# A quarter of the source scores gathered by rows instead of built from one-hot products

## The chip, the cores and the metric

One core of one Trainium2 chip runs the whole program. The metric is the time of one execution on the device, in microseconds (us); the kernel before took 2948.41 us (median of 3 runs, 2946.06 to 2952.38).

## What is computed

Four graph layers over 3125 nodes of width 512 and 53,125 edges (`src`, `dst`, sorted by `dst`), each layer on a normalised copy of x and added back to x:

```
h = relu(layernorm(x)); x += relu(segment_sum((h @ W)[src] * edge_weight, dst))           # layer 0
h = relu(layernorm(x)); x += relu(GCN(h): segment_sum(norm * (h @ W.T + b)[src], dst))    # layer 1
h = relu(layernorm(x)); x += relu((h + segment_sum(h[src], dst)) @ W1 + b1) @ W2 + b2     # layer 2
h = relu(layernorm(x))                                                                    # layer 3, 8 heads of 64
  Wx = h @ Ws[head] + Wb[head]
  s  = leaky_relu(Wx[dst] @ a_w[head, :64] + Wx[src] @ a_w[head, 64:] + a_b[head])
  alpha = softmax of s over the edges of one dst
  x[:, head] += segment_sum(alpha * Wx[src], dst)
```

The change lies in layer 3, in how the term `Wx[src] @ a_w[head, 64:]` reaches the edges. It depends on the source node alone, so the kernel first makes a table of 3125 x 8 numbers (`score_table`), and then needs row `src[e]` of it for every edge e.

## The kernel before, in words

Nodes lie in 25 tiles of 125. The edges are cut into 440 steps (`STEPS`) of up to 128 edges that all belong to one tile of targets. Four stages follow one another: layer 0, by steps; layers 1 and 2, as products with dense blocks of edge counts; a score stage; layer 3's weighted sums, by steps again. In layer 0 and in the last stage GpSimd (POOL) gathers the 128 source rows of each step (2 KB each) from a table in DRAM with one indirect DMA, into a ring of 11 buffers (`ring`), and TensorE (PE) multiplies them with a one-hot matrix into the targets' sums.

The score stage is where the change is. It fills two arrays, edge by step by head: `te`, the targets' part, and `ue`, the sources' part.

- Sources: for a group k of 8 steps (`UG`; there are 55 groups, `NG`), SP loads the edges' source digits, broadcast over partitions (`load_src`), and DVE makes a one-hot matrix of them (`src_hot`, line 1381). For each pair of steps (`source_product`, line 2156) PE multiplies the one-hots with `u3`, a table of three bf16 parts of the scores, 28 node columns by 8 heads, with penalties of -1e30 in it; that is 6 matmuls a pair. DVE's maximum over the 28 columns (`source_max`, line 1432) picks the right one into `ue`.
- Targets: SP loads `dst_places` (`load_dst`), ACT makes one-hots of a group (`dst_hot`, lines 1736 and 1740), PE multiplies them with the tile's own table (line 2140, one small matmul a step), and DVE adds the three parts (line 1417) into `te`.
- Scores: 440 steps are four blocks of 110 (`RB` blocks of `RS`). When a block's `ue` and `te` are there, PE adds and turns it (`edge_scores`, lines 2171 and 2172), DVE scans it for the softmax' maximum (lines 1440 to 1450), and PE turns it back (`turn_scores`, lines 2196 and 2197) for ACT's exponentials. `SCORES_FROM` says after which source group PE does this for blocks 0 to 2; block 3 comes last (`last_scores`).

The order on each engine is the order in which the program is written. PE's loop runs over source pairs (`PAIRS` = 4 a group); after pair n it does the target steps up to `targets_till(n)`, so the 440 targets are spread evenly over the pairs. Buffers that couple the engines: four slots of loaded digits (`NB`), three of one-hots, four PSUM banks of source products (line 2152 waits for `u_sum`).

GpSimd has no work of its own while the source products begin. In its program stand, after the gathers of layer 0: waits for `x_kept`, for all loads of source digits (`sp_in`) and for the last rows of the table; then 25 early gathers of layer 3's rows (line 2292), 8 more once all one-hots are made, then those into the ring (line 2313). Each gather of any of them is one instruction on the queue of POOL.

`ue` lies in `big` from column 2048 on. Its second half shares its place with weights `w3`, which the last products of rows (line 2088) still read when the stage begins; `pj_out` counts those.

Of the kernel before, what the change touches and what calls it, by code (L numbers as in the profile page):

```python
# [26 lines left out]
def build(nc, x_in, src_in, dst_in, w_in, W0_in, W1_in, b1_in, G1_in, g1_in, G2_in, g2_in,  # L27
          Ws_in, Wb_in, aw_in, ab_in, out):
    N, D = x_in.shape
    E = src_in.shape[0]  # L30
    H, _, DP = Ws_in.shape
    TN = 125
    TILES = N // TN
# [26 lines left out]
    RB = 4  # L60
    RS = STEPS // RB
    KB = D // 128
# [12 lines left out]
    UG = 8  # L75
    NG = STEPS // UG
# [5 lines left out]
    PAIRS = UG // 2  # L82
# [1 line left out]
    TCS = STEPS // TC  # L84
    TH = TILES * H

    NP = NG
    NB = 4
    BLOCKS = 7
    BLOCK_ENDS = [TILES * (b + 1) // BLOCKS for b in range(BLOCKS)]  # L90
    LAGS = ((8, "turned"), (10, "first"), (12, "turned_y"), (14, "second"), (18, "turned_h"), (20, "scores"), (23, "rows"))
    SCORES_FROM = (18, 30, 45)
    SLOPE = 0.2
    XQ = TILES // 5
    LOADED = 8
# [41 lines left out]
    with ctx:  # L137
# [3 lines left out]
        def signal(name):  # L141
            return ctx.enter_context(nc.semaphore(name))

        V, A, P, G, S = nc.vector, nc.scalar, nc.tensor, nc.gpsimd, nc.sync
# [7 lines left out]
        src_digits = nc.dram_tensor("src_digits", (3, STEPS, CE), BF16, kind="Internal").ap()  # L152
        kept_x = nc.dram_tensor("kept_x", (TILES, TN, D), F32, kind="Internal").ap()
        score_table = nc.dram_tensor("score_table", (N, H), F32, kind="Internal").ap()
# [16 lines left out]
        src_t = sb("src_t", [CE, STEPS], I32)  # L171
# [298 lines left out]
        u_st = [signal(f"u_st{n}") for n in range(2)]  # L470
# [3 lines left out]
        far_ok = signal("far_ok")  # L474
        dp_ok, sp_ok = signal("dp_ok"), signal("sp_ok")
        te_mm, te_sum = signal("te_mm"), signal("te_sum")
        u_mm, u_sum = signal("u_mm"), signal("u_sum")
        cont_ok, cont_rep = signal("cont_ok"), signal("cont_rep")
        sc_mm, sc_z = signal("sc_mm"), signal("sc_z")
# [78 lines left out]

        def pair_step(n):

            return 2 * n

        def pairs_till(i):
            return sum(pair_step(n) < i for n in range(NP * PAIRS))

# [1227 lines left out]
        def tensor_program():  # L1793
# [366 lines left out]
            def edge_scores(b, half, part):  # L2160

                if half == part == 0:
                    P.wait_ge(pj_out, 3 * TILES)
                    P.wait_ge(te_sum, te_chunks(b))
                    P.wait_ge(u_sum, pairs_till((b + 1) * RS))
                h0 = half * 4
                if b and part == 0:
                    P.wait_ge(alpha_ok, 2 * b + half - 1)
                for j in (2 * part, 2 * part + 1):
                    to = bank[6 + half][0:RS, j * CE:(j + 1) * CE]  # L2170
                    P.matmul(to, ue[:, b * RS:(b + 1) * RS, h0 + j], ident[:, :], start=True, stop=False)
                    last = P.matmul(to, te[:, b * RS:(b + 1) * RS, h0 + j], ident[:, :], start=False, stop=True)
                if part:
                    last.then_inc(sc_mm, 1)

            def last_scores():

                P.wait_ge(pj_out, 3 * TILES)
                P.wait_ge(te_sum, TCS)
                P.wait_ge(alpha_ok, 2 * (RB - 1))  # L2180
                at = [bank[6 + h // 4][0:RS, h % 4 * CE:(h % 4 + 1) * CE] for h in range(H)]
                for h in range(H):
                    P.matmul(at[h], te[:, (RB - 1) * RS:STEPS, h], ident[:, :], start=(h % 4 == 0), stop=False, skip_group_check=True)
                P.wait_ge(u_sum, NP * PAIRS)
                for h in range(H):
                    last = P.matmul(at[h], ue[:, (RB - 1) * RS:STEPS, h], ident[:, :], start=False, stop=True, skip_group_check=True)
                    if h % 4 == 3:
                        last.then_inc(sc_mm, 1)
# [58 lines left out]
        def gpsimd_program():  # L2247
            def gather_first():
                for i in range(STEPS):
                    if i == GATHER_AT:  # L2250
                        G.wait_ge(group_steps, 3)
                        for b in range(BRB):
                            G.indirect_dma_start(
                                out=group_rows[b].bitcast(I32), out_offset=None, in_=edge_rows[:, :],
                                in_offset=bass.IndirectOffsetOnAxis(ap=gchunk[:, b:b + 1], axis=0)).then_inc(rows_in, 16)
                    if i >= RING:
                        G.wait_ge(stepped, step_value(i - RING))
                    G.indirect_dma_start(  # L2258
                        out=ring[:, i % RING, :], out_offset=None, in_=table[0][:, :],
                        in_offset=bass.IndirectOffsetOnAxis(ap=src_t[:, i:i + 1], axis=0)).then_inc(got[i % RING], 16)  # L2260
# [19 lines left out]
            for n in range(TILES - 3, TILES):  # L2280
                wait_stored(G, TABLE_N + n)
            gather_first()


            G.wait_ge(x_kept, 32 * TILES)
# [31 lines left out]
        def sync_program():  # L2317
# [151 lines left out]
                            .to_broadcast([128, GW])).then_inc(slot_in[k % NB], 16)  # L2469

            def load_src(k):
                if k >= NB:
                    S.wait_ge(sp_ok, k - NB + 1)
                for a, (p0, p1) in enumerate(((0, SPL), (SPL, SA), (SA, SK))):
                    S.dma_start(sp[k % NB][p0:p1], src_digits[a, k * UG:(k + 1) * UG, :].rearrange("(a i) e -> a (i e)", a=1)
                                .to_broadcast([p1 - p0, GW])).then_inc(sp_in[k % NB], 16)


# [96 lines left out]
```

## Time and profile before

| | |
|---|---|
| median of the runs | 2948.41 us |
| the profiled execution's own time | 2952.38 us |
| its span | 2951.1 us |
| mean granted TensorE clock | 0.933 |
| score stage, from the first to the last matmul of line 2156 | 2059.7 to 2321.6 us of the span |
| PE busy, DVE busy, POOL busy | 2508.8, 1854.8, 872.3 us |

The profile's times are microseconds from the start of the span. A line such as `L2156 PE MATMUL` names the source line, the engine and the operation; `out<-in` are the program's names. PE is the matmul side of TensorE, PEld its loading of weights. "idle before <-x" is time in which the engine stood idle just ahead of the instruction, and x is what ended it; "issue" and "remote" mean that nothing the profile shows was waited for.

### The profile page before, as it was taken

Reading aid. Unit: us, or ns where it says so; the run is one execution under the profiler, and the core shown is the slowest. Engines: PE = TensorE matmul, PEld = TensorE weight load, DVE = VectorE, ACT = ScalarE, POOL = GpSimd, SP = SyncE. Lnnn points to the kernel's source line nnn. Section 1 sums busy time; section 2 is a strip of 40 time slices with the busy share of each in tenths; the row PEclk is TensorE's granted clock in tenths of the full one; section 3 lists DMA queues with packets and bytes.
Section 4 is the critical chain, followed back from the end, with each engine's and each line's share of the span. In section 5 each row is a group of like instructions: output and inputs, shape, how many; then the busy total and the mean of one; then the engine's idle time right before and its main releaser. Section 6 shows DMA issues by size and latency. Waiting matters only on the chain.

```text
span 2951.1 us, 39280 instructions
## 1 busy us (share of the span) xinstructions
PE 2508.8 (85%) x10397; PEld 1450.1 (49%) x10397; DVE 1854.8 (63%) x4953; ACT 568.5 (19%) x946; POOL 872.3 (30%) x900
## 2 busy tenths in 40 slices
PE   7888988877887777999989999997898588888777
PEld 5534443433444444666555555664787433333332
DVE  7765667586588885657333443334786387776666
ACT  4533310000055553000000000001555100000000
POOL 0366666666400000000000000000002466666665
PEclk9899999898888888999999999998999699999999
DMA  6686655666422112334711121112644466676665
GB/s 164 178 241 175 181 166 167 172 168 179 117 75 86 54 54 65 94 110 112 200 43 57 57 57 54 53 32 61 152 120 138 125 193 202 204 230 189 192 189 167
DMA packets 152926, 389.06 MB, mean 132 GB/s; under 512 B 40735, under 2 KB 42136, under 8 KB 152737
## 3 DMA queue, kind: packets, MB, share of 16 engines
q0 software_dynamic: 71040, 232.25, 27.6%
q1 hardware_dynamic: 81014, 153.03, 18.4%
q8 instruction: 117, 1.92, 0.3%
q10 hardware_dynamic: 683, 1.28, 0.2%
q14 instruction: 72, 0.59, 0.1%
HBM read 333.73 MB, written 52.72 MB: 131 GB/s over the span
## 4 chain that ended last, share of the span: by engine, by line
PE 53%; DVE 23%; issue 10%; DMA 7%; another core or an unknown queue 3%; POOL 2%; ACT 1%; SPq 1%; ACTq 0%; DVEq 0%
PE banks L1841 17%; PE banks L1979 15%; PE banks L1807 7%; DVE spare L1031 4%; PE banks L2156 4%; DVE spare L1030 3%; DMA ring<-edge_counts 3%; PE banks L1971 3%; DMA ring<-table,src_t 2%; POOL ring L2313 2%; DVE sel L1104 2%; PE banks L1796 1%; DVE ring L1583 1%; DVE rstd L884 1%
## 5 line engine op out<-in xcount | busy, mean ns | idle before, releaser
L1841 PE MATMUL banks<-ring,sel 128*125 128x512 f32 x1682 | 891.4, 658 | 160.5 <-issue 116.1
L1841 PEld LDWEIGHTS banks<-ring,sel 128*125 128x125 f32 x1682 | 287.0, 199 | 476.7 <-issue 473.4
L2258 POOL DMA_INDIRECT ring<-table,src_t x440 | 436.8, 993 | 250.5 <-issue 107.7
L2292 POOL DMA_INDIRECT x<-table,src_t x25 | 25.1, 1005 | 1493.1 <-DMA x<-src_digits 1478.4
L2313 POOL DMA_INDIRECT ring<-table,src_t x401 | 386.5, 964 | 227.9 <-PE banks L1845 98.4
L1979 PE MATMUL banks<-acc,ring 125*125 125x512 f16 x1900 | 437.9, 381 | 7.0 <-issue 7.0
L1971 PE MATMUL banks<-spare 128*125 128x325 f16 x1080 | 276.0, 370 | 73.2 <-DVE spare L1031 24.2
L1979 PEld LDWEIGHTS banks<-acc,ring 125*125 125x125 f16 x1900 | 256.9, 137 | 160.4 <-issue 27.2
L1583 DVE TENSOR_TENSOR ring<-ring,banks 128x512 f32<-128x512 f32 x388 | 255.7, 682 | 122.3 <-DMA ring<-table,src_t 99.2
L1971 PEld LDWEIGHTS banks<-spare 128*125 128x125 f16 x1080 | 152.2, 147 | 197.2 <-issue 194.7
L1031 DVE TENSOR_SCALAR spare<-node_scores,flags 128x650 f16<-128x650 f16 x540 | 207.7, 385 | 0.0
L2156 PE MATMUL banks<-bias_bc,spare 123*128 123x224 bf16 x1320 | 165.3, 268 | 28.3 <-issue 15.2
L1807 PE MATMUL banks<-wh,hTh 128*125 128x512 f32 x300 | 137.0, 457 | 58.7 <-DVE hTl L900 22.4
L1030 DVE TENSOR_SCALAR spare<-node_scores,den 128x125 f16<-128x125 f16 x540 | 138.7, 257 | 62.1 <-PE banks L1971 56.8
L1432 DVE TENSOR_REDUCE big<-banks 128x16 f32<-128x448 f32 x220 | 131.4, 618 | 69.6 <-PE banks L2156 57.5
L1979 PE MATMUL banks<-acc,sel 125*125 125x512 f16 x600 | 140.6, 379 | 0.0
L1104 DVE TENSOR_SCALAR sel<-node_iota,dl_t,w_t 128x125 f32<-128x125 f32 x440 | 136.2, 358 | 1.4 <-issue 0.4
L2156 PEld LDWEIGHTS banks<-bias_bc,spare 123*128 123x128 bf16 x1320 | 119.0, 101 | 35.0 <-issue 27.0
L1807 PE MATMUL banks<-wh,hTl 128*125 128x512 f32 x300 | 126.6, 422 | 0.0
L1807 PE MATMUL banks<-wl,hTh 128*125 128x512 f32 x300 | 126.5, 422 | 0.0
L1663 ACT CAST big<-banks 125x650 f16<-125x650 f32 x125 | 90.5, 724 | 173.7 <-PE banks L1971 173.5
L1681 ACT ACTIVATE spare<-banks 125x512 f32<-125x512 f32 x25 | 14.9, 597 | 564.0 <-PE banks L1979 564.0
(408 smaller groups left out, 2970.9 us busy)
## 6 DMA issues: line engine op xcount, KB each, us to landing
ring<-edge_counts SPq DMA_DIRECT2D x38, 683.6 KB
edge_counts<-big SPq DMA_DIRECT2D x25, 683.6 KB
ring<-table,src_t POOLq DMA_INDIRECT x841
sel<-edge_counts SPq DMA_DIRECT2D x12, 683.6 KB
acc<-dst_places SPq DMA_DIRECT2D x28, 256.0 KB
x<-dst_places SPq DMA_DIRECT2D x27, 256.0 KB
acc<-src_digits SPq DMA_DIRECT2D x28, 224.0 KB
x<-src_digits SPq DMA_DIRECT2D x27, 224.0 KB
```

Source lines behind the costliest of these rows:

```text
L1030: V.tensor_scalar(out=low_hot[j % HOTS], in0=low_names, scalar1=low_t[:, j:j + 1], scalar2=None, op0=ALU.is_equal).then_inc(hot_ok, 1)
L1031: V.tensor_scalar(out=key_hot[j % HOTS], in0=key_names, scalar1=key_t[:, j:j + 1], scalar2=None, op0=ALU.is_equal).then_inc(hot_ok, 1)
L1104: V.tensor_scalar(out=sel[:, i % SELS, :], in0=node_iota[:, :], scalar1=dl_t[:, i:i + 1], scalar2=w_t[:, i:i + 1], op0=ALU.is_equal, op1=A ...
L1432: V.tensor_reduce(ue[:, pair_step(n):pair_step(n) + 2, :], bank[2 + n % 4][:, 0:2 * CTH].rearrange("p (i t h) -> p i h t", i=2, h=H), axis ...
L1583: V.tensor_tensor(slot, slot, weights[:, :, None].to_broadcast([CE, H, DP]), ALU.mult).then_inc(scaled, 1)
L1807: last = P.matmul(to, a[:, q, k, :], b[:, k, :], start=(k == 0 and n == 0), stop=(k == KB - 1 and n == 2))
L1841: last = P.matmul(to, sel[:, n % SELS, :], rows, start=False, stop=True, skip_group_check=True)
L1971: last = P.matmul(to, low_hot[j % HOTS], key_hot[j % HOTS][:, h * HALF_W:(h + 1) * HALF_W], start=False, stop=True, skip_group_check=True)
L1979: last = P.matmul(to[0:TN, :], counts_at(n, s), acc16[0:TN, s, half * D:(half + 1) * D], start=(s == half == 0), stop=(s == TILES - 1 and ...
L2156: last = P.matmul(bank[2 + n % 4][:, i * CTH:(i + 1) * CTH], sp_hot[k % 3][0:SK, j * CE:(j + 1) * CE], u3[0:SK, part, :], start=(part == 0 ...
L2258: G.indirect_dma_start(out=ring[:, i % RING, :], out_offset=None, in_=table[0][:, :], in_offset=bass.IndirectOffsetOnAxis(ap=src_t[:, i:i ...
L2313: G.indirect_dma_start(out=rows_at(i), out_offset=None, in_=table[1][:, :], in_offset=bass.IndirectOffsetOnAxis(ap=src_t[:, i:i + 1], axis ...
```

## The change

Every fourth group of 8 steps (k = 3, 7, ..., 51; 13 groups, 104 steps) is no longer computed by products. GpSimd gathers its scores directly: one indirect DMA a step takes 128 rows of 32 bytes from `score_table` into `ue`. The other 42 groups keep their products, and all of the machinery that counts source groups counts 42 (`NP`) now; the target steps, still 440, are spread over 168 pairs instead of 220. The gathers stand on POOL ahead of the wait for `x_kept`. The first 64 wait for the stored table (`u_st`) and for `g2_z`; the last 40 (groups 35 to 51) wait for `pj_out` as well, since their place is that of `w3`. PE's `edge_scores` wait for the gathers of their block (`got_u`, one semaphore a block). `SCORES_FROM` is put in source groups of the new count.

```diff
--- before.py
+++ after.py
@@ -84,12 +84,15 @@
     TCS = STEPS // TC
     TH = TILES * H
 
-    NP = NG
+    PRODUCTS = [k for k in range(NG) if k % 4 != 3]
+    GATHERED = [k for k in range(NG) if k % 4 == 3]
+    NP = len(PRODUCTS)
+    W3_GROUP = next(k for k in GATHERED if (k + 1) * UG * H > KB * D)
     NB = 4
     BLOCKS = 7
     BLOCK_ENDS = [TILES * (b + 1) // BLOCKS for b in range(BLOCKS)]
     LAGS = ((8, "turned"), (10, "first"), (12, "turned_y"), (14, "second"), (18, "turned_h"), (20, "scores"), (23, "rows"))
-    SCORES_FROM = (18, 30, 45)
+    SCORES_FROM = (13, 23, 34)
     SLOPE = 0.2
     XQ = TILES // 5
     LOADED = 8
@@ -474,6 +477,7 @@
         far_ok = signal("far_ok")
         dp_ok, sp_ok = signal("dp_ok"), signal("sp_ok")
         te_mm, te_sum = signal("te_mm"), signal("te_sum")
+        got_u = [signal(f"got_u{n}") for n in range(RB)]
         u_mm, u_sum = signal("u_mm"), signal("u_sum")
         cont_ok, cont_rep = signal("cont_ok"), signal("cont_rep")
         sc_mm, sc_z = signal("sc_mm"), signal("sc_z")
@@ -558,7 +562,7 @@
 
         def pair_step(n):
 
-            return 2 * n
+            return PRODUCTS[n // PAIRS] * UG + 2 * (n % PAIRS)
 
         def pairs_till(i):
             return sum(pair_step(n) < i for n in range(NP * PAIRS))
@@ -2163,6 +2167,7 @@
                     P.wait_ge(pj_out, 3 * TILES)
                     P.wait_ge(te_sum, te_chunks(b))
                     P.wait_ge(u_sum, pairs_till((b + 1) * RS))
+                    P.wait_ge(got_u[b], 16 * sum(i // RS == b for k in GATHERED for i in range(k * UG, (k + 1) * UG)))
                 h0 = half * 4
                 if b and part == 0:
                     P.wait_ge(alpha_ok, 2 * b + half - 1)
@@ -2182,6 +2187,7 @@
                 for h in range(H):
                     P.matmul(at[h], te[:, (RB - 1) * RS:STEPS, h], ident[:, :], start=(h % 4 == 0), stop=False, skip_group_check=True)
                 P.wait_ge(u_sum, NP * PAIRS)
+                P.wait_ge(got_u[RB - 1], 16 * sum(i // RS == RB - 1 for k in GATHERED for i in range(k * UG, (k + 1) * UG)))
                 for h in range(H):
                     last = P.matmul(at[h], ue[:, (RB - 1) * RS:STEPS, h], ident[:, :], start=False, stop=True, skip_group_check=True)
                     if h % 4 == 3:
@@ -2280,6 +2286,18 @@
             for n in range(TILES - 3, TILES):
                 wait_stored(G, TABLE_N + n)
             gather_first()
+
+
+            for q in range(2):
+                G.wait_ge(u_st[q], 16 * len(range(q, TILES, 2)))
+            G.wait_ge(g2_z, TILES)
+            for k in GATHERED:
+                if k == W3_GROUP:
+                    G.wait_ge(pj_out, 3 * TILES)
+                for i in range(k * UG, (k + 1) * UG):
+                    G.indirect_dma_start(
+                        out=ue[:, i, :], out_offset=None, in_=score_table[:, :],
+                        in_offset=bass.IndirectOffsetOnAxis(ap=src_t[:, i:i + 1], axis=0)).then_inc(got_u[i // RS], 16)
 
 
             G.wait_ge(x_kept, 32 * TILES)
@@ -2469,10 +2487,11 @@
                             .to_broadcast([128, GW])).then_inc(slot_in[k % NB], 16)
 
             def load_src(k):
+                g = PRODUCTS[k]
                 if k >= NB:
                     S.wait_ge(sp_ok, k - NB + 1)
                 for a, (p0, p1) in enumerate(((0, SPL), (SPL, SA), (SA, SK))):
-                    S.dma_start(sp[k % NB][p0:p1], src_digits[a, k * UG:(k + 1) * UG, :].rearrange("(a i) e -> a (i e)", a=1)
+                    S.dma_start(sp[k % NB][p0:p1], src_digits[a, g * UG:(g + 1) * UG, :].rearrange("(a i) e -> a (i e)", a=1)
                                 .to_broadcast([p1 - p0, GW])).then_inc(sp_in[k % NB], 16)
```

On POOL, before, between the gathers of layer 0 (line 2258) and those into the last stage's ring (line 2313); `table` holds rows of 512 numbers, `src_t` the indices:

```order
L2258 DMA ring<-table,src_t 128x512 x144
L2292 DMA x<-table,src_t 128x512 x21
L2292 DMA acc<-table,src_t 128x512 x4
L2292 DMA x<-table,src_t 128x512 x4
L2292 DMA acc<-table,src_t 128x512 x4
L2313 DMA ring<-table,src_t 128x512 x11
```

The same place in the changed program, where line 2264 was 2258, 2310 was 2292 and 2331 was 2313:

```order
L2264 DMA ring<-table,src_t 128x512 x144
L2298 DMA big<-score_table,src_t 128x8 x104
L2310 DMA x<-table,src_t 128x512 x21
L2310 DMA acc<-table,src_t 128x512 x4
L2310 DMA x<-table,src_t 128x512 x4
L2310 DMA acc<-table,src_t 128x512 x4
L2331 DMA ring<-table,src_t 128x512 x11
```

104 gathers are put in; nothing else moves on this engine.

On PE, before, the end of the score stage: the last source pairs (line 2156), the scores of block 3 (lines 2183 and 2186) and the turning of its edges (line 2213):

```order
L2140 MATMUL banks<-stage,spare 128x24
L2140 REGISTER_ALU
L2140 ISA
L2140 MATMUL banks<-stage,spare 128x24
L2156 MATMUL banks<-bias_bc,spare 128x224 x24
L2183 MATMUL banks<-ident,ring 110x128 x8
L2186 MATMUL banks<-ident,big 110x128 x8
L2213 MATMUL banks<-ident,edge 8x110 x8
```

The same place in the changed program (2160 was 2156, 2188 and 2192 were 2183 and 2186, 2202 and 2203 were 2196 and 2197):

```order
L2160 MATMUL banks<-bias_bc,spare 128x224 x24
L2202 MATMUL banks<-ident,acc 128x110
L2203 MATMUL banks<-zero,acc 128x110
L2202 MATMUL banks<-ident,acc 128x110
L2203 MATMUL banks<-zero,acc 128x110
L2202 MATMUL banks<-ident,acc 128x110
L2203 MATMUL banks<-zero,acc 128x110
L2202 MATMUL banks<-ident,acc 128x110
L2203 MATMUL banks<-zero,acc 128x110
L2188 MATMUL banks<-ident,ring 110x128 x8
L2192 MATMUL banks<-ident,big 110x128 x8
```

The second half of block 2 is turned after the last source pairs now; before, that turning stood two groups of pairs earlier.

## Rows read from the trace of the kernel before

**Rows 1.** cost groups, score stage: count | busy us, mean ns | idle before and its releasers

```profile
L2156 PE MATMUL banks<-bias_bc,spare 123*128 123x224 bf16 x1320 | 165.3, 268 | 28.3 <-issue 15.2 <-DVE big L1432 12.8
L1432 DVE TENSOR_REDUCE big<-banks 128x16 f32<-128x448 f32 x220 | 131.4, 618 | 69.6 <-PE banks L2156 57.5 <-remote 10.3
...
L2140 PE MATMUL banks<-stage,spare 126*128 x440 | 53.6, 180 | 24.8 <-issue 23.4
...
L1740 ACT ACTIVATE spare<-x,hot_bias,hot_scale 126x1024 bf16<-126x1024 bf16 x26 | 32.3, 1241 | 12.2 <-PE banks L2140 11.6
```

**Rows 2.** line 2156 by stretch: length, PE and PEld busy (count), PEclk, DMA share, GB/s

```profile
2059.20:2265.30 206.10, 145.45 (x1196) 106.38 (x1197) 0.96 0.49 131
2265.30:2276.50 11.20, 7.00 (x59) 4.90 (x57) 1.00 0.56 149
2276.50:2301.60 25.10, 4.36 (x15) 1.34 (x13) 0.57 0.68 196
```

**Rows 3.** line 2140 by stretch, same columns

```profile
2059.20:2265.30 206.10, 49.27 (x405) 40.14 (x405) 0.96 0.49 131
...
2276.50:2301.60 25.10, 0.71 (x4) 0.50 (x5) 0.57 0.68 196
```

**Rows 4.** timeline of PE, score stage: start, busy us, what, count

```profile
2101.40 0.73 PE L2156 MATMUL banks<-bias_bc,spare 123*128 123x224 bf16 x6
2101.97 0.31 PE L2140 MATMUL banks<-stage,spare 126*128 x2
2102.22 0.74 PE L2156 MATMUL banks<-bias_bc,spare 123*128 123x224 bf16 x6
```

**Rows 5.** stretches, all work: length, PE, PEld, DVE, ACT, POOL busy, PEclk, share, GB/s

```profile
2059.20:2265.30 206.10, 183.16 (x1763) 167.62 (x1762) 163.45 (x298) 123.61 (x117) 0.00 (x0) 0.96 0.49 131
2265.30:2276.50 11.20, 9.35 (x93) 8.39 (x91) 7.93 (x14) 5.14 (x5) 8.91 (x8) 1.00 0.56 149
2276.50:2301.60 25.10, 4.76 (x19) 1.85 (x18) 1.64 (x3) 0.00 (x0) 16.23 (x17) 0.57 0.68 196
2301.60:2309.60 8.00, 7.87 (x59) 7.37 (x58) 2.78 (x5) 4.07 (x4) 3.29 (x4) 0.64 0.24 65
2309.60:2317.40 7.80, 0.00 (x0) 0.00 (x0) 1.24 (x3) 0.00 (x0) 4.29 (x5) 0.79 0.72 202
```

**Rows 6.** timeline of PE and POOL around 2281 us

```profile
2280.44 0.95 POOL L2292 DMA_INDIRECT x<-table,src_t  x1 [0.30 <-issue]
2280.55 0.10 PEld L2156 LDWEIGHTS banks<-bias_bc,spare 123*128 123x128 bf16 x1 [1.30 <-issue]
...
2281.70 0.95 POOL L2292 DMA_INDIRECT x<-table,src_t  x1 [0.30 <-issue]
2281.97 0.10 PEld L2156 LDWEIGHTS banks<-bias_bc,spare 123*128 123x128 bf16 x1 [0.60 <-issue]
```

**Rows 7.** timeline of POOL and ACT around 2300 us

```profile
2296.84 0.95 POOL L2292 DMA_INDIRECT acc<-table,src_t  x1 [0.30 <-issue]
...
2301.76 0.96 ACT L1762 ACTIVATE big<-banks 128x440 f32<-128x440 f32 x1 [31.25 <-remote]
```

**Rows 8.** stretches in layer 0 and the last stage, columns of rows 5

```profile
160.00:185.00 25.00, 22.57 (x61) 10.75 (x60) 17.07 (x54) 8.28 (x22) 17.65 (x18) 0.98 1.05 281
700.00:712.00 12.00, 7.22 (x15) 2.26 (x14) 6.58 (x23) 0.00 (x0) 8.95 (x11) 0.77 0.74 210
2616.00:2626.00 10.00, 7.82 (x22) 3.29 (x21) 6.96 (x13) 1.56 (x4) 6.63 (x7) 0.94 0.95 299
```

**Rows 9.** line 2292 on POOL: duration ns min/median/max, first and last start

```profile
L2292 POOL DMA_INDIRECT x<-table,src_t x25: 945/949/1862, 2265.3 to 2309.2; - x25
```

**Rows 10.** timeline of SP, first load of the stored score table

```profile
2046.82 0.34 SPq L2515 DMA_DIRECT2D sel<-score_table  x1
```

**Rows 11.** DMA queues, 2044 to 2047 us: packets, MB, share of 16 engines

```profile
q1 hardware_dynamic: 130, 0.00, 2.4%
```

**Rows 12.** DMA queues, 2265 to 2310 us

```profile
q0 software_dynamic: 2171, 7.12, 56.7%
```

## The prediction

> **What bounds the kernel now.** I read the cost groups of the score stage first, since all that the change touches lies there. They show PE as the engine that sets the pace: 1320 source matmuls and 440 target matmuls, with 12.8 us of waiting for DVE's maximum and the rest of the idle time put down to "issue"; DVE, in turn, waited 57.5 us for PE [rows 1]. Then the stage cut into stretches. In the first 206.1 us PE works through 1196 of the 1320 source matmuls, which is 199.3 of 220 pairs, and 405 of 440 targets [rows 2, 3]. So the stage runs at 1.03 us a pair, with PE busy for 183 of the 206 us, DVE for 163, ACT for 124 and POOL not at all [rows 5].
>
> The rest is the surprising part. At 2265.3 POOL begins its early gathers. For 11.2 us all goes on as before. From 2276.5 to 2301.6 it does not: in 25.1 us PE does 15 source and 4 target matmuls, DVE has 3 instructions, ACT none [rows 2, 3, 5]. The timeline of that stretch shows PE's weight loads 0.6 and 1.3 us apart, with "issue" in front of them, and POOL starting one gather each 1.25 us with only its 0.30 us of issue between them [rows 6]. POOL's last one of this burst starts at 2296.84 and ends at 2297.8; at 2301.76 ACT runs again after 31.25 us without work [rows 7]. In the 8 free us that follow PE is busy for 7.87, then POOL issues eight more, and for 7.8 us PE does nothing again [rows 5]. I call this the freeze. It comes with back-to-back gathers, and it hits engines that have nothing to do with them.
>
> **The change part by part.**
>
> - Source pairs. 13 of 55 groups go: 52 pairs, 312 matmuls, 52 maxima of DVE, 13 one-hots, 13 triples of loads. A pair's six matmuls hold PE for 0.57 us, from 2101.40 to the next target matmul at 2101.97 [rows 4]; at most they are worth 0.73 us, the busy time of the six. POOL's early burst begins when the last source digits have landed. In the new order that is with 20 of 168 pairs and some 43 targets to go, against 20.7 pairs and 35 targets before, so the end of the stage is as it was and the saving falls ahead of it: 199.3 less 148 is 51.3 pairs, times 0.57 is 29 us (37 at 0.73). DVE does not take PE's place: its 163 us of the 206 lose 52 x 0.618 = 32 us too [rows 1, 5]. ACT's two passes of a target group now have to fit in 1.31 groups for each source group: its 124 us of work go into about 177 us, so it stays behind PE. I take 29, from the row of the six in their own surroundings.
> - Turning of block 2. It now stands right behind the last pairs, and the scores of block 3 wait for its exponentials, one ACT instruction of 0.96 us [rows 7] with PE's turn before it. I take 2 us, between 0 and 4.
> - Waits on `got_u`. Block 0 is scored from the 14th source group of the new count on (`SCORES_FROM` 13). Its 24 gathers are among the first 24, block 1's among the first 52. If gathers run at 1.25 us they are long there; the wait costs nothing where nothing else holds the stage.
> - The gathers themselves. 104 instructions on POOL, the engine that had nothing to do here, so as work they are hidden. What is behind them on POOL is the wait for the last source digits, which came at 2265.3 before and comes after the last new gather in any case. Each is one indirect DMA of 128 rows as the early ones are, which took 949 ns [rows 9] plus 0.30 of issue [rows 6]. They wait for the stored score table; SP passes the same wait at 2046.82 [rows 10]. `pj_out`, for the last 40, is complete before the 65th. So POOL issues without a pause from 2047 to 2047 + 104 x 1.25 = 2177.
> - The freeze. An early burst of 1.25 us spacing froze the engines 11.2 us after its start and let them go 4.0 us after POOL's last instruction [rows 5, 7]. Applied here it runs from about 2060 (the engines issue less just before the stage, so a little later than 2058) to 2181: 121 us. PE's pace within it is (15 + 4) / 25.1 = 0.76 matmuls per us against (1196 + 405) / 206.1 = 7.77 [rows 2, 3], one tenth. So 0.9 x 121 = 109 us are lost. From below it is nothing, if rows of 32 bytes do not do what rows of 2 KB do.
>
> Which of the two ends? The question is whether the freeze comes from the bytes or from POOL's unbroken issuing. The bytes explain it badly. In layer 0, from 160 to 185, the DMA engines carried 281 GB/s at a share of 1.05 with 18 gathers among it, and PE was busy for 22.6 of 25 us; from 2616 to 2626 299 GB/s and 7.8 of 10 us. From 2276.5 to 2301.6 there were 196 GB/s at a share of 0.68, and PE stood [rows 5, 8]. The stretch from 700 to 712 in layer 0 is like the freeze in a mild form: 11 gathers in 12 us, 210 GB/s, and PE down to 7.2 busy us [rows 8]. What the bad stretches have in common is POOL without a pause, not traffic. A gather of 128 rows is the same instruction with the same number of rows whatever their length. That is why I take the upper end.
>
> The Trainium skill argues the other way. SBUF — State Buffer, section "Who interferes with whom", says that a DMA never contends with a compute engine, and that what looks like it is POOL kept from writing descriptors by DVE. By that rule the new gathers would be free and the time 2921. The trace does not agree with the first half of it: POOL ran at its usual 0.95 us and the others stood.
>
> The sum goes against the profiled execution's own 2952.4 us: minus 29, plus 2, plus 109 is 3034. That execution was 4.0 us above the median of the runs, so the forecast in terms of the median is 3030.
>
> **The rivals.**
>
> - Free gathers (faster). The 32-byte rows don't freeze anything. Then 2952.4 - 29 + 2 - 4 = 2921. For it: only 4 KB per gather are moved, and I have no row of a burst of small gathers; if the shared resource is filled by the data side of each gather, little is left of it. Against it: the comparison of stretches above. It decides as soon as the freeze costs less than 27 us, a quarter of what I give it.
> - Queues. The small rows crowd the DMA engines beside the loads of digits (share 0.49 [rows 5]) without stopping the engines. From below: 130 packets, most of them score rows being stored, took 2.4% of 16 engines for 3 us [rows 11], 1.15 us in all, 9 ns each; 128 of them are nothing. From above: a packet of the early gathers took 0.567 x 45 x 16 / 2171 = 188 ns [rows 12]; 128 of these are 1.5 us on each of 16 engines, more than POOL's 1.25. Then the gathers would get half of the engines at best, take 104 x 3 = 312 us, end at 2359 and hold block 3's scores, which would be due some 70 us earlier: 2921 + 70 = 2991. Between the two the time is about 2975. The Trainium skill (DMA: Bandwidth & Descriptors, "Bandwidth") measures 0.68 us of DMA time for a 4 KB transfer of 64 packets; by that estimate the gathers never queue. No run here shows it.
> - A milder freeze, say the 7.2 of 12 us at 700, would be read as part of the first rival's boundary: 0.4 x 121 = 48 us lost and 2969.
>
> **How the numbers follow.** Freeze 0.55, free gathers 0.33, queues or a mild freeze 0.12. The likeliest alone gives 3030 with its own range 3005 to 3045: 0.85 to 0.95 of 115 to 125 us lost, and 26 to 37 saved. Without free gathers the range would hold about two thirds, so it has to reach them: 2916 to 3046, most of whose middle is empty. A change under 0.2% (5.9 us) can't be told from none here. Only the third case can end near zero. Faster 0.35, same 0.02, slower 0.63.
>
> **What would show it.** The count of matmuls of the source line between 2060 and 2180: under 200 for the freeze, over 550 without. POOL's gathers: spacing near 1.25 us, the last one ending near 2177. Where PE runs free it should take (206 - 29) / 148 = 1.20 us a pair, since each pair carries 2.68 targets instead of 2.03 and the same scores. The last turning and block 3's scores lie within 2 us of the last pair. If the new gathers come slower than 1.4 us apart, my freeze loses its ground, as layer 0's stretch with 18 in 25 us had none. If they freeze nothing at 1.25 us, the bytes were the cause after all and I am wrong by 109 us.

## The result, and the profile after

| | before | after |
|---|---|---|
| median of the runs | 2950.39 us (4 runs, 2946.06 to 2954.83) | 3058.38 us (4 runs, 3048.1 to 3062.45) |
| the profiled execution's own time | 2952.38 us | 3038.2 us |
| granted clock | 0.933 | 0.914 |
| score stage, first to last source matmul | 2059.7 to 2321.6 us, 261.9 us | 2048.1 to 2413.3 us, 365.2 us |

The ratio is 1.0361, with a 95% interval of 1.0327 to 1.0394: 108 us slower. The forecast was 3030 with a range up to 3046. The direction held and so did the freeze as its cause; the time lies 28 us above the forecast and 12 above the range.

The page's cost groups of the kernel after (count | busy us, mean ns | idle before, releasers), which answer to [rows 1]; line 2160 is the source product now, 1436 its maximum, 2298 the new gathers:

```profile
L2298 POOL DMA_INDIRECT big<-score_table,src_t x104 | 98.4, 946 | 1291.2 <-DMA score_table<-node_scores 1256.0
...
L1436 DVE TENSOR_REDUCE big<-banks 128x16 f32<-128x448 f32 x168 | 101.6, 619 | 198.3 <-remote 139.9
L2160 PE MATMUL banks<-bias_bc,spare 123*128 123x224 bf16 x1008 | 141.7, 284 | 94.3 <-issue 75.5
```

PE's idle time ahead of the source products rose from 28.3 to 94.3 us and DVE's ahead of the maxima from 69.6 to 198.3, and most of both is put down to "issue" and "remote": nothing that the profile knows was waited for. The stage by stretches, all work, as in [rows 5]:

```profile
2053.00:2182.50 129.50, 13.71 (x54) 5.34 (x52) 10.14 (x23) 5.19 (x6) 85.14 (x90) 0.50 0.13 21
2182.50:2352.30 169.80, 145.13 (x1332) 128.83 (x1332) 116.46 (x204) 114.18 (x108) 0.00 (x0) 0.93 0.41 123
...
2363.00:2384.00 21.00, 4.22 (x16) 1.34 (x15) 0.76 (x2) 0.00 (x0) 16.09 (x17) 0.51 0.72 210
```

For 129.5 us PE has 54 matmuls, 0.42 a us, with its clock at the lower level (0.50) and the DMA engines at a share of 0.13. Then it runs free, and the burst of early gathers stops it once more from 2363 to 2384, as it did before. The timeline where the new gathers end (start, busy us, what, idle before):

```profile
2168.44 0.94 POOL L2298 DMA_INDIRECT big<-score_table,src_t  x1 [0.30 <-issue]
...
2178.12 0.35 PE L2160 MATMUL banks<-bias_bc,spare 123*128 123x224 bf16 x1 [2.45 <-issue]
...
2179.53 0.18 PE L2144 MATMUL banks<-stage,spare 126*128 x1 [1.05 <-issue]
...
2181.67 1.69 DVE L1436 TENSOR_REDUCE big<-banks 128x16 f32<-128x448 f32 x3 [12.70 <-remote]
2181.78 1.24 ACT L1744 ACTIVATE spare<-acc,hot_bias,hot_scale 126x1024 bf16<-126x1024 bf16 x1 [49.08 <-remote]
```

GpSimd's last new gather ends at 2169.4. For 12 us more nothing runs but single matmuls of PE; then DVE and ACT (which had stood for 49 us) go on about 0.1 us apart.

The engines don't stop whole. What is left of their work comes in steps: PE's two single matmuls above start 1.41 us apart, and through the freeze most of its single instructions start on a grid of 0.70 us. SP's loads show the step best. Six of them in the freeze, and three right after it:

```profile
2067.49 7.70 SPq L2494 DMA_DIRECT2D acc<-src_digits  x6
...
2183.77 1.01 SPq L2494 DMA_DIRECT2D acc<-src_digits  x3
```

Six loads in 7.70 us, the last of them 0.70 long, are 1.40 us from one to the next; after the freeze a load takes a third of a us. DVE's maxima start at 2074.55, 2096.25, 2120.74, 2145.94 and 2168.34, 22 to 25 us apart, and each time PE begins its next pair within 0.2 us of the maximum's end. So inside the freeze PE is held twice: by its own steps, and by the maxima of DVE, which must clear a bank before PE can fill it again.

### The profile page after: what moved, and what is told of

It is laid out like the page before. It is cut to its first block, busy times and chain, and to the rows that moved or that the text cites. A ratio compares the mean times of both kernels' runs of the same rounds, so it can differ in the third digit from the quotient of the medians.

```text
span 3036.9 us, 38594 instructions
## 1 busy us (share of the span) xinstructions
PE 2486.5 (82%) x10085; PEld 1423.8 (47%) x10085; DVE 1823.3 (60%) x4888; ACT 568.3 (19%) x946; POOL 966.9 (32%) x1004
## 4 chain that ended last, share of the span: by engine, by line
PE 52%; DVE 21%; issue 10%; another core or an unknown queue 7%; DMA 6%; POOL 2%; ACT 1%; SPq 0%; ACTq 0%; DVEq 0%
PE banks L1845 18%; PE banks L1983 15%; PE banks L1811 7%; DVE spare L1035 4%; PE banks L2160 3%; DVE spare L1034 3%; PE banks L1975 3%; DMA ring<-edge_counts 3%; POOL ring L2331 2%; DMA ring<-table,src_t 2%; DVE sel L1108 2%; PE banks L1800 1%; DVE rstd L888 1%; PE banks L2063 1%
## 5 line engine op out<-in xcount | busy, mean ns | idle before, releaser
L1845 PE MATMUL banks<-ring,sel 128*125 128x512 f32 x1682 | 877.2, 649 | 156.6 <-issue 112.4
L2298 POOL DMA_INDIRECT big<-score_table,src_t x104 | 98.4, 946 | 1291.2 <-DMA score_table<-node_scores 1256.0
L1436 DVE TENSOR_REDUCE big<-banks 128x16 f32<-128x448 f32 x168 | 101.6, 619 | 198.3 <-remote 139.9
L2160 PE MATMUL banks<-bias_bc,spare 123*128 123x224 bf16 x1008 | 141.7, 284 | 94.3 <-issue 75.5
L2160 PEld LDWEIGHTS banks<-bias_bc,spare 123*128 123x128 bf16 x1008 | 95.2, 105 | 106.8 <-issue 101.0
L858 DVE TENSOR_TENSOR stage<-banks,stage 128x500 bf16<-128x500 f32 x110 | 74.3, 675 | 84.8 <-remote 57.9
```

What stands on the lines that cost most here:

```text
L1436: V.tensor_reduce(ue[:, pair_step(n):pair_step(n) + 2, :], bank[2 + n % 4][:, 0:2 * CTH].rearrange("p (i t h) -> p i h t", i=2, h=H), axis ...
L1845: last = P.matmul(to, sel[:, n % SELS, :], rows, start=False, stop=True, skip_group_check=True)
L2160: last = P.matmul(bank[2 + n % 4][:, i * CTH:(i + 1) * CTH], sp_hot[k % 3][0:SK, j * CE:(j + 1) * CE], u3[0:SK, part, :], start=(part == 0 ...
```

## The experiments

Every run is compared with runs of the kernel before on the same chip at the same time. Their median was 2960.05 us for the kernels without gathers, with paced gathers, with memsets counted in one semaphore, and with early gathers moved; 2953.25 for the repeat with memsets, the memset of 160 columns, the 64 rows, and the first kernel with both gains; 2934.67 for 512 and 340 columns and the bursts; 2933.18 for the 16 rows and the last two kernels. Stretches are in the columns of [rows 5]; "distance" is from the start of one gather to the next.

**Without the gathers.** Each group's eight gathers become one memset, and PE's waits count the memsets; the scores of 104 steps are left out. (The gather is shortened here, and the two changed waits of PE aren't shown.)

```diff
-                for i in range(k * UG, (k + 1) * UG):
-                    G.indirect_dma_start(out=ue[:, i, :], ...).then_inc(got_u[i // RS], 16)
+                last = G.memset(ue[:, k * UG:(k + 1) * UG, :], 0.0)
+                last.then_inc(got_u[0], 1)
```

> The changed kernel without its 104 gathers: GpSimd fills the 13 groups of ue with zeros by 13 memsets instead (the scores of these edges are left out), all else as changed. Theory A (the gathers freeze the other engines): the score stage runs free, the first matmul of the source line to the last takes 262 - 29 + 5 = 238 us instead of 365, and the time is 2950 - 25 = 2925. Theory B (the new order of pairs, targets and scores is itself slow, the gathers only happen to be beside it): the stage stays above 300 us and the time above 2990.

2934.48 us, ratio 0.9916 (0.9893 to 0.9938). The source line takes 239.1 us from its first matmul to the end of its last, 22.8 less than before. All of the loss belongs to the gathers.

**The gathers paced by PE.** Gather j waits until PE has done 1.4j - 10 pairs.

```diff
+                    at = 14 * (GATHERED.index(k) * UG + i % UG) // 10 - 10
+                    if at > 0:
+                        G.wait_ge(u_mm, at)
                     G.indirect_dma_start(
```

> The changed kernel with the same 104 gathers, but gather j waits for source pair 1.4 j - 10, so that GpSimd issues one in about 1.7 us instead of 1.25. Theory A1 (only an unbroken row of gathers freezes, a pause lets the others catch up): no freeze in the stage, time 2925 to 2935, faster than the kernel before. Theory A2 (each gather costs the others a fixed amount whenever it is issued): the 122 us lost come back in another place, time about 3050.

2930.25 us, ratio 0.9900 (0.9879 to 0.9922). From 2060 to 2230 PE does 7.7 matmuls a us with 96 gathers beside it:

```profile
2060.00:2230.00 170.00, 141.45 (x1311) 125.34 (x1310) 118.31 (x213) 115.03 (x108) 95.39 (x96) 0.91 0.51 133
```

The same 104 gathers with the same bytes cost nothing that can be seen when they stand about 1.7 us apart.

**GpSimd busy without gathers.** The kernel of the first experiment with 16 chained memsets of 128 x 512 ahead of each of its own.

> As e1_none, with 208 memsets of 128 x 512 on GpSimd in a row that nothing reads, so that GpSimd is busy for some 130 us in the place of the gathers but issues no DMA (the scores of the 104 steps are left out). If it is GpSimd's being busy that freezes the others: time about 3050. If it is the gathers' descriptors and completions: as e1_none, 2925.

2987.35 us, ratio 1.0093 (1.0065 to 1.0122): 53 us above the kernel without gathers. The stop, from 2131 to 2173, is total, but the waits of the stretch name it: for 43.1 us PE's line 2177 waits for GpSimd's memset of `big`. PE's scores of block 0 waited for the last of all the memsets, since this kernel counts them in one semaphore. It was a flaw of the experiment, so it was repeated with each block waiting for its own memsets:

> The changed kernel without its new gathers (the source scores of those 104 steps are left out) and with GpSimd kept busy by 208 memsets of 128 x 512 instead, one behind the other without a pause, from 2049 to 2174; the products of each block wait only for the memsets of their own block. The repeat of the run in which one semaphore for all blocks held PE from 2131 to 2174. Theory: busy GpSimd alone stops nobody; the source line lasts within 5 us of the 238.7 us without gathers and memsets, the kernel is 25 us below the kernel before. Rival (GpSimd's unbroken issue of anything freezes the rest): over 100 us more.

2937.3 us, ratio 0.9936 (0.9915 to 0.9957):

```profile
2064.00:2177.00 113.00, 90.28 (x845) 78.94 (x842) 82.84 (x144) 74.62 (x72) 102.94 (x197) 0.92 0.43 127
```

GpSimd busy for 103 of 113 us, PE at 7.5 matmuls a us. A busy GpSimd without DMAs stops nobody. It is 16 us below the kernel before where 25 were expected, and its source line takes 243.9 us, 5 more than without memsets; what these few us are wasn't looked into.

**The kernel before, with 20 of its 25 early gathers moved forward.** They stand ahead of the wait for the digits, one for each 8 source pairs.

> The kernel before with 20 of its 25 early gathers (groups 0 to 3, whose places no slot of digits uses) moved ahead of the wait for the last digits, one each 8 source pairs; the other 5 stay behind that wait. If rows of 2 KB freeze by their unbroken row as well: the 25 us of standstill at 2276 to 2301 go, and about 20 to 25 us are saved, 2927. If that standstill had another cause (the end of the loads, ACT's exponentials): within 5 us of 2950.

2930.15 us, ratio 0.9895 (0.9860 to 0.9931). The standstill of [rows 5] from 2276.5 is the same mechanism, and cost the kernel before some 28 us: the source line takes 233.6 us now against 261.9.

**The gathers further apart without a wait.** A memset ahead of each keeps GpSimd in unbroken work and moves the gathers apart. (A wait for the last memset, behind the last gather, isn't shown.)

```diff
+                    n = GATHERED.index(k) * UG + i % UG
+                    if n:
+                        G.wait_ge(filled, n)
+                    G.memset(ring[:, RING - 1, 0:160], 0.0).then_inc(filled, 1)
                     G.indirect_dma_start(
```

> The changed kernel with one small memset of GpSimd ahead of each new gather (160 columns of a buffer that nobody uses then). GpSimd stays unbroken in work, no wait on PE is added; only the gathers stand further apart, about 1.5 us instead of 1.25. Theory B (a gather hands over work that takes longer to be carried out, some 1.37 us, than its 1.25 us of issue; the rest piles up, and while there is a pile the other engines stand; the release 12 us after the last of 104 gathers gives 1.25 + 12/104 = 1.365): no pile at 1.5 us, no freeze, the source line lasts 238 to 245 us, the kernel lands within 10 us of the one without gathers, 25 us below the kernel before. Theory A2 (GpSimd without a pause freezes the rest): a freeze from 2053 to some 2205, the source line over 370 us, the kernel 110 us or more above the kernel before.

3050.01 us, ratio 1.0306 (1.0277 to 1.0336): 97 us above the kernel before where the theory had 25 below. The distance was 1.40 us, not 1.5, and at 1.40 the freeze is all there. But its end had changed: the last gather starts at 2189.1, and

```profile
2192.80 0.62 DVE L1437 TENSOR_REDUCE big<-banks 128x16 f32<-128x448 f32 x1 [14.14 <-remote]
2192.91 1.24 ACT L1745 ACTIVATE spare<-x,hot_bias,hot_scale 126x1024 bf16<-126x1024 bf16 x1 [29.71 <-remote]
```

only 2.7 us after GpSimd was done, instead of 12. The same with 512 and with 340 columns:

> As the run with a memset of 160 columns between the gathers, with 512 columns instead: GpSimd is unbroken in work still, no wait on PE, the gathers stand some 1.67 us apart. Theory C (each gather holds something that the other engines' instructions need too, for 1.35 us whatever its rows; this is what the releases say: 12 us after the last gather at 1.25 us apart, 17 us at 1.21, under 3 us at 1.40. The engines get what the gathers leave): at 1.67 a fifth is left, as at the 1.72 of the paced run, and nothing freezes; the source line lasts 238 to 245 us, the kernel is 20 to 25 us below the kernel before. Theory A2 (an unbroken GpSimd that gathers is what freezes): frozen from 2060 to 2222, 150 us or more above the kernel before.

> The same with 340 columns: the gathers some 1.54 us apart, between the 1.40 that froze and the 1.6 to 1.7 of the paced runs. Theory C: 12% is left over for the others. A need of the free running engines under that gives a time 20 us below the kernel before; one above it slows them for 160 us to something between 0.77 and 7.8 matmuls a us. I expect the latter, the kernel 20 to 80 us above the kernel before. Theory A2: 130 us above it or more.

With 512 columns, 2912.16 us, ratio 0.9934 (0.9915 to 0.9954), distance (2213.9 - 2032.9) / 103 = 1.76 us. With 340, 2932.4 us, ratio 0.9995 (0.9979 to 1.0011), distance 1.58. First the wide one while its new gathers run and in the early burst that follows, then the narrow one:

```profile
2050.00:2214.00 164.00, 137.00 (x1272) 121.08 (x1273) 120.83 (x201) 111.49 (x105) 144.32 (x187) 0.93 0.50 133
2240.00:2262.00 22.00, 4.25 (x18) 1.70 (x16) 3.67 (x5) 1.84 (x2) 15.70 (x16) 0.52 0.71 204
```

```profile
2060.00:2160.00 100.00, 78.64 (x648) 65.40 (x648) 62.62 (x109) 56.98 (x56) 88.17 (x128) 0.83 0.45 118
```

So 7.8 matmuls a us at 1.76, 6.5 at 1.58, under 1 at 1.40 and 0.42 at 1.25. Not GpSimd's lack of a pause does it (it had none at 1.76 either) but how close the gathers stand. The rise between 1.40 and 1.6 is steep; the cost I gave the 340 columns, 20 to 80 us above the kernel before, was too high.

**Fewer rows in a gather**: 64, then 16 of the 128.

```diff
-                        out=ue[:, i, :], out_offset=None, in_=score_table[:, :],
-                        in_offset=bass.IndirectOffsetOnAxis(ap=src_t[:, i:i + 1], axis=0)).then_inc(got_u[i // RS], 16)
+                        out=ue[0:64, i, :], out_offset=None, in_=score_table[:, :],
+                        in_offset=bass.IndirectOffsetOnAxis(ap=src_t[0:64, i:i + 1], axis=0)).then_inc(got_u[i // RS], 16)
```

> The changed kernel whose new gathers take 64 rows instead of 128 (the source scores of the other 64 edges of those 104 steps are left out). If what piles up is counted in rows, the spacing decides: at 0.9 us apart or more, 64 rows come no faster than 71 a us, less than the 74 a us of the paced gathers that froze nothing, so no freeze, and a time about 25 us below the kernel before. If it is counted in instructions, the freeze is there as long as the gathers run: at 0.9 to 1.25 us apart some 85 to 120 us lost, the kernel 60 to 100 us above the kernel before.

> The changed kernel whose new gathers take 16 rows instead of 128 (the source scores of the other edges of those steps are left out). If the hold belongs to the instruction, the freeze stays as it was with 64 rows: 85 us or more above the kernel before. If a part of it goes with the rows, an eighth of them leaves the others more room, and the kernel is within 20 us of the kernel before.

3057.54 us, ratio 1.0355 (1.0328 to 1.0382) with 64 rows; 3036.49, ratio 1.0351 (1.0329 to 1.0373) with 16. An eighth of the rows changes nothing: the hold belongs to the instruction. With 16 rows GpSimd is quicker (0.85 us a gather), and the others stand no shorter. The first start is at 2036.8, and of the end the trace shows:

```profile
2155.86 0.84 POOL L2298 DMA_INDIRECT big<-score_table,src_t  x1 [0.30 <-issue]
...
2182.49 1.69 DVE L1436 TENSOR_REDUCE big<-banks 128x16 f32<-128x448 f32 x3 [2.95 <-remote]
...
2182.60 1.24 ACT L1744 ACTIVATE spare<-acc,hot_bias,hot_scale 126x1024 bf16<-126x1024 bf16 x1 [37.23 <-remote]
```

That is 25.8 us after GpSimd's last gather had ended. (One single maximum stands between, at 2178.91, as those inside the freeze.) Put side by side:

| 104 new gathers | mean distance, us | last gather's end to release | first start to release | a gather |
|---|---|---|---|---|
| 16 rows | 1.16 | 25.8 | 145.7 | 1.40 |
| 64 rows | 1.22 | 19.0 | 145.9 | 1.40 |
| 128 rows (the change) | 1.29 | 12.3 | 145.9 | 1.40 |
| 128 rows, 160 columns of memset | 1.40 | 2.7 | 147.9 | 1.42 |

The distance falls and the lag grows by the same amount, as if each gather held something that the other engines need for 1.40 us, and gathers issued faster than that queued up. The step of 1.40 us between SP's loads above is the same time, read in another way. When the gathers stand further apart than that, the rest is left to the others, and at 1.7 us it is enough for them.

**Bursts.** Distance 1.25 in a burst, and a wait for PE ahead of each burst, of 8 gathers and of 26.

```diff
+                    if n % 8 == 0 and 14 * n // 10 > 10:
+                        G.wait_ge(u_mm, 14 * n // 10 - 10)
```

> The changed kernel with its gathers in 13 bursts of 8, back to back in a burst at 1.25 us; each burst waits until PE has reached the pair at which the paced run let its first one go, so that the mean distance stays near 1.7 us. Theory C with the onset of the traces (the engines run on for 11 us of back-to-back gathers): a burst is over in 10 us, nothing freezes, the time is that of the paced run, 20 to 30 us below the kernel before. Rival (the onset comes sooner the second time, since what was used up doesn't come back in a pause of 4 us): each burst costs a few us, 13 x 3 = 40, and the kernel is 10 us above the kernel before.

> The same in 4 bursts of 26: 32.5 us each. Theory C: the engines run for 11 us and stand for the 21 us left and the 3 to 4 of the release, 4 x 24 x 0.93 = 90 us lost against the paced run; the kernel 60 us above the kernel before. If bursts don't matter and only the mean rate of the gathers does, it is 20 us or more below the kernel before.

Bursts of 8: 2962.96 us, ratio 1.0099 (1.0061 to 1.0138); my rival was right that the onset comes sooner, but the price was 28 us, not 10. Bursts of 26: 3020.21, ratio 1.0290 (1.0242 to 1.0338), 86 us where I had 60. The burst of 26 that starts at 2108.3, cut in pieces:

```profile
2108.30:2111.00 2.70, 2.39 (x27) 2.12 (x25) 2.29 (x5) 2.00 (x3) 2.09 (x3) 1.00 0.62 192
2111.00:2114.00 3.00, 1.64 (x16) 1.15 (x13) 0.62 (x1) 0.33 (x1) 2.39 (x3) 1.00 0.63 176
2114.00:2117.00 3.00, 1.91 (x11) 1.19 (x12) 0.00 (x0) 0.00 (x0) 2.13 (x3) 0.51 0.10 8
...
2145.00:2148.00 3.00, 2.29 (x16) 1.88 (x17) 3.00 (x6) 2.80 (x3) 0.00 (x0) 0.50 0.21 72
```

The engines slow down from the third us on, not the twelfth, and come back 36.9 us after the burst's start (ACT at 2145.17), which is 1.42 a gather. The 11.2 us of grace in [rows 5] aren't a constant. What sets it stays open. Whether one larger gather in place of several pays, which a price by instruction suggests, wasn't tried.

**Both gains in one kernel.** 20 early gathers stand between the new ones (one after every fourth from the 16th on), each held back until PE has done 1.3 pairs more.

> Both gains in one kernel: the new gathers and 20 of the 25 early gathers of layer 3's rows stand in one row on GpSimd, each held back until PE has done 1.3 pairs more (124 gathers over 161 pairs, some 1.6 us apart). Alone the paced new gathers gave 29.8 us and the early ones moved forward 29.9 us against the same runs of the kernel before. If the two are independent, the stage lasts 238 us less the 28 us of the early burst's standstill at its end, and the kernel is 55 us below the kernel before (ratio 0.981). If 1.6 us apart with 2 KB rows among them is already too close, it is 25 us or less below.

2921.28 us, ratio 0.9888 (0.9864 to 0.9911): 32 us, not 55. The 13 early gathers left still ran in bursts of 5 and 8 at the stage's end. So the waits for PE went, and a memset of 512 columns came ahead of every gather of the stage; in a second kernel also ahead of the first 10 into the ring.

```diff
             def pace():
-                at = 13 * items[0] // 10 - 8
+                if items[0]:
+                    G.wait_ge(filled, items[0])
                 items[0] += 1
-                if at > 0:
-                    G.wait_ge(u_mm, at)
+                G.memset(ring[:, RING - 1, :], 0.0).then_inc(filled, 1)
```

> The changed kernel with 20 of the early gathers moved in between the new ones (one after every fourth from the 16th on), and a memset of 512 columns ahead of each of them and of the 13 that follow when the digits have landed. No wait on PE. All gathers but those into the ring then stand 1.7 us or more apart. Theory C: no engine is held between the first source product and the last; the 20 us of standstill that the run with 1.76 us still had from 2240 to 2262 go, the source line lasts 215 to 222 us, and the kernel is 35 to 45 us below the kernel before (ratio 0.985 to 0.988). Rival (the end of the stage is held by something else, such as the turning of the last blocks): no better than the 32 us of the version paced by PE.

> The same with the memset also ahead of the first 10 gathers into the ring, where the last scores are turned. Theory C: PE, ACT and DVE stood for some 10 us beside that burst; those go, while the ring is filled 5 us later, which 33 steps with rows gathered early can hide: 5 to 10 us below the run before it. Rival: the ring's rows are needed at once, and it is 5 us above it.

2888.28 us, ratio 0.9851 (0.9832 to 0.9870); with the ring's gathers spaced too 2887.31, ratio 0.9835 (0.9818 to 0.9852), no difference that can be told. The first of them over its whole source line, 208 us long:

```profile
2050.00:2258.50 208.50, 176.12 (x1630) 157.17 (x1628) 152.80 (x262) 132.00 (x124) 188.68 (x245) 0.92 0.52 145
```

7.8 matmuls a us from end to end, with the new and the moved gathers beside them. This is 45 us below the kernel before and 4.9% below the change as it was made.

## Why the prediction was right in kind and wrong in size

- *Source pairs, minus 29.* Shown. The free stretch after the freeze did 822 source matmuls, 137 pairs, in 169.8 us: 1.24 us a pair, where the forecast had 1.20. 148 pairs at 1.24 are 183 us instead of 177, so of the 206 us 23 were saved; without gathers it was 22.8. The step was mis-sized by 6 us.
- *Turning of block 2, plus 2.* From the first early gather to the end of the last source matmul it is 61.0 us (2352.3 to 2413.3) against 56.3 before: plus 4.7, just beyond the 4 allowed for. How much of this is the turning wasn't told apart.
- *Waits on `got_u`, nothing.* No wait of PE for a gather stands in the trace after; they weren't taken out by themselves.
- *Gathers hidden as work, spacing 1.25.* Shown: mean 946 ns and 0.30 of issue. With two short pauses the mean distance was 1.29.
- *A freeze, by close gathers and not by bytes.* Shown, by the paced run, the memsets, and the runs with 64 and 16 rows; the free gathers fall as a rival, and so do the queues: from 2060 to 2180 the packets of the gathers took 6.9% of the DMA engines' time. (The 2975 that the prediction put between 2921 and 2991 isn't their middle either, which is 2956.) "POOL's unbroken issuing" was half of it: unbroken work at 1.76 us froze nothing. The distance counts, and the limit that I named, 1.4 us, was about right by luck: layer 0's stretch of [rows 8] with 18 gathers in 25 us had its gathers 1.39 apart on average and PE went on, while at 1.40 the score stage stands. So the distance alone doesn't tell what a stage loses. Layer 0's longest close row of gathers, 16 of them 1.26 apart, in two halves:

```profile
694.20:704.00 9.80, 8.57 (x23) 3.64 (x22) 9.24 (x30) 0.96 (x2) 7.63 (x8) 1.00 0.62 168
704.00:714.30 10.30, 6.75 (x11) 2.92 (x12) 2.93 (x9) 0.00 (x0) 7.64 (x8) 0.62 0.73 206
```

The second half is slower and its clock is down, but PE is busy for 6.75 of 10.3 us, not for a tenth. Layer 0 does 2.4 matmuls a us where it runs free (61 in 25 us [rows 8]) and the score stage 7.8; whether this is why it suffers less wasn't tested.
- *The freeze's end, 4 us after POOL's last instruction: this is the step that failed.* I carried a lag over from a burst of 25 to a row of 104. The lag grows with the number: by the table the release is at 1.40 us a gather from the first start. The rows had it: 25 gathers from 2265.3 [rows 9] and the release at 2301.76 [rows 7] are 36.5 us, 1.46 a gather, against the 1.25 at which all but the first two were issued. A lag of 4 us is what is left over of a row of 25; of 104 it is 12. With 1.40 the forecast's freeze would have lasted to 2047 + 146 = 2193 instead of 2181, 12 us more.
- *A tenth of the pace inside: failed too.* It was 0.42 matmuls a us instead of 0.76, 5% of 7.77. Measured, 129.5 us with 54 matmuls, which are worth 7 us of free work, are 122.5 us lost where I had 109.

In the profiled executions the stage grew by 103 us against the forecast's 82: 13.5 for the freeze, 6 for the saving, 3 for the tail, a us too many from the rounding of the rates. Their own times differ by 86, and the medians by 108. The profiled execution of the kernel after began its score stage at 2048.1, 11.6 us sooner than the one of before, in code that the change doesn't touch, and took 5.9 us less after its end; its 3038.2 lies below all four other runs. Where these spent the difference no trace shows.

The rule of the Trainium skill that the prediction weighed (SBUF — State Buffer, "Who interferes with whom": a DMA never contends with a compute engine) doesn't hold for these gathers: with the DMA engines at a share of 0.13 PE, DVE and ACT stood for 129 us.

## What to carry to other kernels

GpSimd's indirect gathers have a limit that stands in no engine's busy time: here one in 1.40 us, for 16 as for 128 rows. Issued faster in a stage of many short instructions, they made PE, DVE and ACT stand until 1.40 us for each of them had gone by; 1.7 us apart they cost nothing. It isn't a price of each gather everywhere: the kernel before has 841 into its ring alone, 1177 us at 1.40, and PE was idle for only 442 us in all. Look in the windows for stretches where PE, DVE and ACT fall together, idle on "issue" and "remote", beside gathers 1.25 us apart. Before adding gathers to such a stage, divide its time by their number, keep them 1.7 us apart or more, and spread the bursts that are there already. A useless memset ahead of each was enough: the best version gained 45 us, where leaving the 52 pairs out without any gather gained 26.

## What the runs showed of the hardware

- From the first gather's start to the release it was 1.40 to 1.42 us a gather over 104 gathers, in four kernels with 16, 64 and 128 rows of 32 bytes, and 1.42 over bursts of 26. With 25 gathers of rows of 2 KB it was 1.46 in the kernel before and 1.42 in the changed one (2352.3 to 2387.9). DVE and ACT are let go about 0.1 us apart.
- Inside the freeze SP issued one load in 1.40 us, and most of PE's single instructions stood on a grid of 0.70 us, for 12 us after GpSimd's last gather too.
- In the score stage, at distances of 1.25, 1.40, 1.58 and 1.76 us, PE did 0.42, 0.8, 6.5 and 7.8 matmuls a us.
- What is held stays open. The Trainium skill (Runtime: NRT & Kernel Launch, "Instruction fetch mechanics") says that each engine draws its instructions in through a DMA queue of its own, in blocks of 16 KiB ahead of time. That would fit engines which run on for some us and then stop together. The trace neither shows nor excludes it: between 2060 and 2180 there is no packet on an instruction queue, where PE used so few instructions that it may have needed none, and in the free 140 us from 2200 to 2340 there were 12 on one (q8) and 3 on the other (q14). The steady step of 0.70 us doesn't look like whole blocks that come late. Whether a plain DMA from GpSimd's queue does the same as a gather wasn't tried.
- In the freezes of the changed kernel the granted clock of PE went to the lower level (0.50 and 0.51), and it came back after them; the 0.93 of the free stretch after, against 0.96 before, may be part of the 1.24 us a pair.
